# A graph network's value sweep: its gathered rows kept in DRAM, its four weighted one-hots dealt to three engines anew

## The diff under test

The score sweep's ring is stored, group by group, to a DRAM tensor `rows_h2` by plain DMAs of SyncE (512 KB a group); a gather waits until the group that it overwrites is stored. The value sweep does not gather: SyncE loads the groups back in the same order, the first four before the scores are finished. Of the four weighted one-hots, VectorE makes head 0 for two tiles at a time (plain one-hots times a broadcast weight), ScalarE scales heads 1 and 2, and GpSimd makes head 3 tile by tile with a compare-and-multiply from `iota_f`. GpSimd also copies the weights of a group (before: VectorE) and clears one half of `acc`. VectorE's add of a tile now follows in the tile's own step, where it was two steps behind.

```diff
+        rows_h2 = dram("rows_of_h2_by_position", [P, T * F])
...
-        s_rowsB = [sem("key_rows0"), sem("key_rows1")]
+        s_rows = [sem(f"rows_moved{k}") for k in range(S4)]
+        s_rowsB = s_rows[0:2]
         s_relB = [sem("rel_rows0"), sem("rel_rows1")]
-        s_dloB = [sem("dlo_rows0"), sem("dlo_rows1")]
+        s_dloB = s_rows[2:4]
...
-        rounds = {n: r for r, n in enumerate(("L0h1", "L0h2", "L1C", "L2A", "L2C", "L2D", "L2F", "L3"))}
+        rounds = {n: r for r, n in enumerate(("L0h1", "L0h2", "L1C", "L2A", "L2D", "L2F", "L3"))}
...
+        def copied(i, h):
+            return (2 * (NG // 2) if h < 2 else 2 * G) * 16 + (i + 1) * 16
+        def reloaded(i, h):
+            return copied(G - 1, h) + (i + 1) * 16
...
-            rel_rows("L2A", 1)
+            def rel_row_l2a(i, h):
+                sp.wait_ge(ph("rel_used"), rel_rounds["L2A"] * G * S4 + half_no(i, h) + 1)
+                rows_h = relT_dram[1][tiles_of(i, h), :].rearrange("t e -> (t e)")
+                sp.dma_start(relB[:, h % 2, :], rows_h.partition_broadcast(P)).then_inc(s_relB[h % 2], 16)
+            def rows_out(i, h):
+                sp.wait_ge(s_gath[h], gathered("L2A", i))
+                sp.sem_inc(s_gate, 1)
+                sp.dma_start(rows_h2[:, ds((i * U + h * HU) * F, HU * F)].rearrange("p (k f) -> p k f", f=F),
+                             ring[:, h * HU:(h + 1) * HU, :]).then_inc(s_rows[h], 16)
+            def rows_in(i, h):
+                sp.wait_ge(ph("ring_free"), RING["L2C"] * G * S4 + half_no(i, h) + 1)
+                sp.sem_inc(s_gate, 1)
+                sp.dma_start(ring[:, h * HU:(h + 1) * HU, :],
+                             rows_h2[:, ds((i * U + h * HU) * F, HU * F)].rearrange("p (k f) -> p k f", f=F)).then_inc(s_rows[h], 16)
+            for h in range(S4):
+                rel_row_l2a(0, h)
+                if h >= 2:
+                    rows_out(0, h - 2)
+            with sp.Fori(1, G) as i:
+                for h in range(S4):
+                    rel_row_l2a(i, h)
+                    rows_out(*((i, h - 2) if h >= 2 else (i - 1, h + 2)))
+            for h in (2, 3):
+                rows_out(G - 1, h)
+            for h in range(S4):
+                sp.wait_ge(s_rows[h], copied(G - 1, h))
+            for h in range(S4):
+                rows_in(0, h)
...
+            with sp.Fori(1, G) as i:
+                for h in range(S4):
+                    rows_in(i, h)
...
                         gate(ph("ring_free"), RING[name] * G * S4 + half_no(i, h) + 1)
+                        if name == "L2A" and not (isinstance(i, int) and i == 0):
+                            gate(s_rows[h], copied(i - 1, h))
...
-            gate(ph("scored"), SCORED["L2A"])
-            gathers("L2C", 1, t_h2, F, ring)
+            gate(ph("sm_back"), 4)
+            nc.gpsimd.memset(accf[:, 0:HALF_ACC], 0.0).then_inc(ph("L2C_zeroed"), 1)
+            def tile_weights(i, h):
+                s = h % 2
+                nc.gpsimd.tensor_copy(relw[:, s, :, 0:1], rec[1][:, tiles_of(i, h), 1:2]).then_inc(ph("L2C_weights"), 1)
+                nc.gpsimd.tensor_copy(relw[:, s, :, 1:5], alpha[:, tiles_of(i, h), :]).then_inc(ph("L2C_weights"), 1)
+            def last_head(i, h, nxt):
+                s = h % 2
+                m = half_no(i, h)
+                gate(ph("L2C_weights"), m * 2 + 2)
+                for k in range(HU):
+                    gate(ph("L2C_product"), m * HU + k + 1)
+                    nc.gpsimd.tensor_scalar(ohw[:, k % 4, 3 * P:4 * P], iota_f[:, :], relw[:, s, k, 0:1],
+                                            relw[:, s, k, 4:5], ALU.is_equal, ALU.mult).then_inc(ph("L2C_helped"), 1)
+                    if k == 3 and nxt:
+                        tile_weights(*nxt)
+            tile_weights(0, 0)
+            with pool.Fori(0, G - 1) as i:
+                for h in range(S4):
+                    last_head(i, h, (i, h + 1) if h < S4 - 1 else (i + 1, 0))
+            for h in range(S4):
+                last_head(G - 1, h, (G - 1, h + 1) if h < S4 - 1 else None)
...
-            link(V.memset(accf, 0.0))
-
-            def weighted_one_hots(i, h):
+            link(V.memset(accf[:, HALF_ACC:2 * HALF_ACC], 0.0))
+            def plain_one_hots(i, h):
+                s = h % 2
+                one_hots(ohm[:, s * HU:(s + 1) * HU, :], 1, i, h).then_inc(ph("L2C_plain"), 1)
+            def first_head(i, h, k):
                 s = h % 2
                 m = half_no(i, h)
-                st_ = Steps(dve, ph("L2C_weights"), 0, 0)
-                st_.start = m * 2
-                st_.link(V.tensor_copy(relw[:, s, :, 0:1], rec[1][:, tiles_of(i, h), 1:2]))
-                st_.link(V.tensor_copy(relw[:, s, :, 1:5], alpha[:, tiles_of(i, h), :]))
-                one_hots(ohm[:, s * HU:(s + 1) * HU, :], 1, i, h).then_inc(ph("L2C_plain"), 1)
+                dve.wait_ge(ph("L2C_weights"), m * 2 + 2)
+                dve.wait_ge(ph("L2C_plain"), m + 1)
+                dve.wait_ge(ph("L2C_product"), m * HU + k + 2)
+                V.tensor_tensor(ohw[:, k % 4:k % 4 + 2, 0:P], ohm[:, s * HU + k:s * HU + k + 2, :],
+                                relw[:, s, k:k + 2, 1:2].to_broadcast([P, 2, P]), ALU.mult).then_inc(ph("L2C_onehot"), 1)
             def values_l2c(i, h, nxt):
@@ -1214,21 +1287,20 @@
                     V.tensor_tensor(part, part, ps[:, k % 4, :].unsqueeze(1), ALU.add).then_inc(ph("L2C_added"), 1)
                 for k in range(HU):
-                    dve.wait_ge(ph("L2C_product"), m * HU + k + 1)
-                    V.tensor_scalar(ohw[:, k % 4, 0:P], iota_f[:, :], relw[:, s, k, 0:1],
-                                    relw[:, s, k, 1:2], ALU.is_equal, ALU.mult).then_inc(ph("L2C_onehot"), 1)
-                    if k == 3 and nxt:
-                        weighted_one_hots(*nxt)
-                    if k >= 2:
-                        dve.wait_ge(ph("L2C_added"), m * HU + k - 2 + 4)
-                        add(k - 2)
-                for k in (HU - 2, HU - 1):
+                    if k % 2 == 0 and k < HU - 2:
+                        first_head(i, h, k + 2)
+                    elif k == HU - 2 and nxt:
+                        first_head(*nxt, 0)
                     dve.wait_ge(ph("L2C_added"), m * HU + k + 4)
                     add(k)
+                    if k == 3 and nxt:
+                        plain_one_hots(*nxt)
             link(V.tensor_scalar(flags, bc(deg[1][:, :], 12), 0.0, None, ALU.is_gt))
             dve.sem_inc(ph("flags_ready"), 1)
-            weighted_one_hots(0, 0)
+            dve.wait_ge(ph("L2C_zeroed"), 1)
+            plain_one_hots(0, 0)
+            first_head(0, 0, 0)
             with_next(dve, values_l2c)
...
-                    for hd in range(1, 4):
+                    for hd in range(1, 3):
...
-                pe.wait_ge(s_gath[h], gathered("L2C", i))
+                pe.wait_ge(s_rows[h], reloaded(i, h))
                 for k in range(HU):
-                    pe.wait_ge(ph("L2C_onehot"), m * HU + k + 1)
+                    pe.wait_ge(ph("L2C_helped"), m * HU + k + 1)
+                    if k % 2 == 0:
+                        pe.wait_ge(ph("L2C_onehot"), m * QU + k // 2 + 1)
```

More of the change, by code:

```diff
@@ L289, in gnn_stack @@
         s_scd = sem("scatter_order_done")
-        s_gate = sem("pool_gate")
+        s_gate = sem("gate")
         s_rec = sem("rec_back")
@@ L344, in gnn_stack @@
         ROOTD = float(F) ** -0.5
+        HALF_ACC = NB * 256
         def half_no(i, h):
```

## The computation

```python
alpha = jnp.einsum('ehc,ehc->eh', q[dst], k[src]) / jnp.sqrt(jnp.float32(C))   # the score sweep
amax = jax.ops.segment_max(alpha, dst, num_segments=n)
p = jnp.exp(alpha - amax[dst])
denom = jax.ops.segment_sum(p, dst, num_segments=n) + 1e-16
out = jax.ops.segment_sum(p[:, :, None] * v[src], dst, num_segments=n)         # the value sweep
out = out / denom[:, :, None]
```

## Baseline

| | us |
|---|---|
| time, median of 3 runs (6306.47 to 6312.12) | 6306.6 |
| the profiled execution: its own time / its span | 6324.2 / 6322.4 |
| busy in the span: PE, DVE, ACT, POOL | 3112.5, 3196.4, 1013.7, 4311.9 |
| value sweep: start of its first and of its last matmul (L1866) | 3690.3, 4263.7 |
| score sweep and softmax: first gather for them (L614), first matmul of the value sweep | 3050.4, 3690.3 |

### One profiled run, no edit

How to read it: one execution, slowest core, us unless ns; L and a number is a source line. 1 busy time by engine, 2 the same in 40 slices (tenths; PEclk the granted TensorE clock), 3 DMA queues, 4 the chain that set the end, 5 groups by cost and what they waited for, 6 DMA issues and landing times.

```text
span 6322.4 us, 75370 instructions
## 1 busy us (share of the span) xinstructions
PE 3112.5 (49%) x16552; PEld 2140.9 (34%) x16561; DVE 3196.4 (51%) x6381; ACT 1013.7 (16%) x3725; POOL 4311.9 (68%) x4783
## 2 busy tenths in 40 slices
PE   3434345433335702444777557779766633323333
PEld 2333344423325602443333222224333333322333
DVE  8888322232235842333788888881366653352111
ACT  1121000000000000000355446660000022210000
POOL 1787777767777776776577747750477677736774
PEclk9999999955555555665999879999766655555666
DMA  2212111221123503333222311120344433321222
GB/s 55 62 24 66 41 48 48 47 27 26 26 16 75 110 1 69 79 80 65 65 77 76 74 31 47 47 38 25 93 127 128 110 94 97 98 54 43 51 51 42
DMA packets 238933, 384.52 MB, mean 61 GB/s; under 512 B 98245, under 2 KB 124338, under 8 KB 238770
## 3 DMA queue, kind: packets, MB, share of 16 engines
q0 software_dynamic: 146208, 263.16, 18.9%
q1 hardware_dynamic: 92666, 120.69, 7.2%
HBM read 363.52 MB, written 20.04 MB: 61 GB/s over the span
## 4 chain that ended last, share of the span: by engine, by line
POOL 48%; issue 28%; DVE 11%; PE 7%; DMA 2%; DVEq 1%; POOLq 1%; ACT 0%; SPq 0%; ACTq 0%; PEldq 0%
POOL work L614 36%; POOL rec_by_dst L575 6%; POOL rec_by_src L575 4%; DVE acc L1214 3%; PE ps L1866 2%; PE ps L1899 1%; POOL idx_slot L609 1%; PE ps L1901 1%; PE ps L1694 1%; DVE work L1218 1%; DVE work L715 1%; DVEq L368 1%; DVE work L761 1%; PE ps L1686 0%; DMA work<-t_v,idx_slot 0%
## 5 line engine op out<-in xcount | busy, mean ns | idle before, releaser
L614 POOL DMA_INDIRECT work<-t_v,idx_slot x1248 | 1270.7, 1018 | 366.3 <-issue 332.0
L614 POOL DMA_INDIRECT work<-t_h,idx_slot x1248 | 1217.6, 976 | 442.3 <-issue 324.6
L1629 PE MATMUL ps<-work 128*128 128x128 f32 (+1 forms) x2496 | 659.5, 447 | 718.7 <-DMA work<-t_v,idx_slot 369.2
L1629 PEld LDWEIGHTS ps<-work 128*128 128x128 f32 x2496 | 588.3, 331 | 766.6 <-issue 742.7
L817 DVE TENSOR_TENSOR work<-rec_d,iota_f 128x1024 f32<-128x1024 f32 (+1 forms) x208 | 255.1, 1227 | 649.6 <-PE ps L1629 457.9
L817 DVE TENSOR_TENSOR work<-rec_s,iota_f 128x1024 bf16<-128x1024 f32 x104 | 127.4, 1225 | 804.0 <-PE ps L1629 803.4
L1866 PE MATMUL ps<-work 128*128 128x512 f32 x832 | 436.1, 674 | 155.6 <-DVE work L1218 137.6
L575 POOL DMA_INDIRECT rec_by_src<-sc_rec_s,sc_idx x400 | 427.7, 1069 | 115.5 <-issue 106.3
L614 POOL DMA_INDIRECT work<-t_xl,idx_slot x416 | 413.9, 995 | 120.1 <-issue 111.0
L614 POOL DMA_INDIRECT work<-t_k,idx_slot x416 | 402.8, 968 | 120.1 <-issue 111.0
L575 POOL DMA_INDIRECT rec_by_dst<-sc_rec_d,sc_idx x400 | 403.5, 1009 | 115.5 <-issue 106.7
(11 more groups left out here) (379 smaller groups left out, 5995.1 us busy)
## 6 DMA issues: line engine op xcount, KB each, us to landing
work<-relT_by_dst SPq DMA_DIRECT2D x156, 256.0 KB
work<-t_v,idx_slot POOLq DMA_INDIRECT x1248
work<-t_h,idx_slot POOLq DMA_INDIRECT x1248
work<-relT_by_src SPq DMA_DIRECT2D x52, 256.0 KB
work<-dloT_by_src SPq DMA_DIRECT2D x52, 256.0 KB
work<-loT_src SPq DMA_DIRECT2D x50, 256.0 KB
work<-loT_dst SPq DMA_DIRECT2D x50, 256.0 KB
work<-t_xl,idx_slot POOLq DMA_INDIRECT x416
```

Source lines behind the costliest of these rows:

```text
L614: nc.gpsimd.indirect_dma_start(landing[:, h * HU + k, 0:width], None, table, bass.IndirectOffsetOnAxis(ap=idx_slot[:, h * HU + k:h * HU + ...
L1629: ins = M.matmul(psum_blocks[:, ds(b, 1), 0:width], oh[:, s, :], ring[:, h * HU + k, 0:width].unsqueeze(1), start=False, stop=False)
```

## Measured

Faster: a run takes 1.5% less time than it did.

The changed kernel takes 6212.4 us (6206.58 to 6216.71) against 6309.25 us: a ratio of 0.9846, with a 95% interval of 0.9829 to 0.9863, or 97 us less. The forecast was 64 us less.

What follows compares the result with a forecast made beforehand. VectorE was taken to bound the value sweep: 9.7 us a group, 503 us, 71 less; a halved memset saves a few more, score-sweep gates and stores may cost 5 to 15. Forecast 6245 us, range 6195 to 6305.

Steps and rivals of the forecast that it cites:

- VectorE bounds the sweep: Layer 2's first value sweep: VectorE's adds, single-tile one-hots and plain one-hots come to 489 of 574 us.
- The wait of TensorE for VectorE's one-hots: Value sweep: the prediction said TensorE mostly waits for the one-hots, beside its claim that VectorE bounds.
- ScalarE is close behind: Value sweep: three scalings of 0.389 us make 1.17 us a tile, of 1.38.
- eight one-hots of 0.365 us become four pairs of 0.38 us: Value sweep, VectorE, per group: pair operations estimated between the 128-column and 1024-column rows, 1.52 us in the sum.
- every second add then waits 0.23 us for the one before: Value sweep, VectorE: adds stand back to back, estimated at four times 0.23 us a group, 0.92 in the sum.
- a group would take 9.7 us: Value sweep, VectorE: adds 5.49, plain one-hot 1.23, pairs 1.52, add waits 0.92, registers 0.5; 503 us for the sweep.
- the 0.5 us for registers: Value sweep, VectorE: the last term of the sum for a group, 0.5 us.
- its 71 us: Value sweep: the predicted saving, with the sweep at 503 us.
- gathers leaving the value sweep give nothing: Value sweep: the gathers were not its bound, so nothing is gained directly from their leaving.
- gates and stores cost the score sweep 5 to 15 us: Score sweep, paced by GpSimd's gathers: one more gate per group and 26 MB of stores may cost 5 to 15 us.
- GpSimd's weighted one-hot takes 0.35 to 0.6 us: Value sweep, GpSimd's new operation: 0.35 to 0.6 us, judged by its 128x128 select of 0.294 us.
- The way to a slower kernel that the forecast feared: Value sweep: GpSimd's one-hot over 1.4 us paces tiles at 1.6 us, kernel near 6400 us; slower overall had chance 0.12.

## Looking back

### Why the forecast held in direction and range, and where its reasons failed

**The main cause.** The change took 97 us off a kernel of 6309, nearly all in the value sweep (573.4 to 476.5 us). The main cause is an order of work that it brought along: VectorE makes the head-0 one-hots ahead across the end of a group of eight tiles and adds each tile in its own step. Put into the old kernel alone, with nothing moved off VectorE, that saved 49 us: VectorE was as busy as before (461.2 us, before 465.3) and idle for 64 us of the sweep instead of 110. Storing and reloading the rows saved nothing alone (ratio 1.000), but another 31 us on top of the order (80 us together): a group of gathers occupies GpSimd for 10.26 us, which hid under a group of 11.0 us and stood in the way once a group could take 9.4 (490.4 us over 52 groups). That it is GpSimd's rate, and not VectorE slowed beside gathers, was shown by leaving VectorE's two copies out of the reordered sweep that gathers: 27 us less work, and no gain (6261.3 us). The rest of the 97 us lies in what also went to GpSimd. VectorE's two copies take 0.52 us a group, 27 us in all, and its memset ahead of the sweep fell from 10.7 to 5.4 us. With order, reload, copies and memset, but without the pairs, the kernel took 6201.1 us, against 6225.5 with order and reload alone; copies and memset were not tried apart from GpSimd's head there. The pairs and GpSimd's head gave nothing: with the pairs undone the kernel took 6201.1 us, with the head back on ScalarE (pairs in place) 6207.3 us, against 6212.4 us.

**That VectorE bounds the sweep, at 489 of 574 us busy:** right as far as it went, but the 489 us are rows added up, and instructions overlap: with its copies too, VectorE was busy for 465.3 us. So 110 us, 2.1 us a group, were idle, and the forecast left them unnamed. About 100 us of them were the pause: three adds in a row, of which two wait for the one before (23.0 us in all), a wait ahead of the one-hots for the next group (23.6 us, for which the profile names no cause), and one for TensorE (53.6 us), which itself stood idle at a group's end for about 2 us. About half of the gain was there, and the reload's 31 us hung on it. The wait of TensorE for VectorE's one-hots, 137.6 us, was on a row that the forecast cited. It was read as a sign that VectorE is busy; it was a sign that VectorE does its work in the wrong order.

**That ScalarE is close behind, three scalings of 0.389 us making 1.17 us of a tile's 1.38:** not so. The scalings overlap as well: the row that gives their length has ScalarE busy for 385.3 us, 0.93 us a tile. It did not pace the changed sweep: with all three heads on it the changed kernel was as fast (6207.3 us), so nothing was won by taking one away.

**That eight one-hots of 0.365 us become four pairs of 0.38 us:** this is the step that failed. The pair took 0.42 us, and since consecutive instructions overlap, a single one-hot costs its engine about 0.31 us, from its own start to the add's. Against that, every second add then waits 0.23 us for the one before, 44.9 us in all, as the forecast expected. Together 0.93 us a tile with pairs, 0.92 without. In the forecast's terms the pairs were to spare 1.4 us a group and cost 0.92, a net gain of 25 us over the sweep; they lost 7 (476.5 against 469.2 us with the pairs undone). What they spared of VectorE's busy time, 43.5 us, came back as 49.5 us of waiting.

**That a group would take 9.7 us, by adding up 5.49, 1.23, 1.52, 0.92 and 0.5:** 9.16. Its first three terms, 8.24 us, are durations laid end to end; by overlap VectorE was busy for 7.69 us a group (399.9 over 52). The waits came to 1.48 where it had 1.42, but not as named: the 0.5 us for registers show as no idle time, and in their place VectorE waited 28.6 us, 0.55 a group, ahead of its pairs. Above all the sum has no pause at the group's end. The old sweep had 64 us that no operation of VectorE's filled even by the forecast's way of adding (574 less 489, less 21 for the copies); the new sum let them go without a reason, and without that it could not have come near its 71 us. That the forecast, 64 us less, had the direction and took the 97 us into its range was luck in that part: of what it named as gain, the copies and the memset were left, and the pairs were not.

**That gathers leaving the value sweep give nothing:** true alone (6304.4 us with the reload alone), and false together with the order (31 us). A bound that lies 7% under the present one (10.26 against 11.0 us a group) is the next bound, and a change that lowers the first by 15% meets it.

**That gates and stores cost the score sweep 5 to 15 us:** 536.0 against 537.2 us; they cost nothing that shows. GpSimd's gathers still pace it, at 0.97 us each and 0.27 of issue.

**That GpSimd's weighted one-hot takes 0.35 to 0.6 us:** its median was 0.79 us and its mean 1.03. It paced nothing because 1.03 us lies under the 1.14 us that a tile takes (476.5 us over 416). The way to a slower kernel that the forecast feared, an operation over 1.4 us, was nearer than the forecast had it.

### What to carry to other kernels

When one engine is "busy 85% and bounding", look in its timeline at the missing 15% first: if it repeats at every loop boundary, making the next group's inputs ahead of the last group's outputs may be worth more than moving work to other engines, and adds no work to any. Take the missing part from the time in which the engine ran at all, not from counts times durations: here these overstated VectorE by 45 us of 574 (511 with the copies, against 465.3) and ScalarE by a quarter. Before taking an engine's load off as "not the bound", compare its time per group with the bound that is to be lowered; the reload here was worth 0 or 31 us depending on that alone. Merging two small operations into one pays less, or nothing, when the second of them was hiding a wait.

### What the runs showed of the hardware that was not expected

GpSimd's operation on 128x128 f32 took 0.79 us at its median, and 2.10 us when VectorE's 128x1024 comparison of two SBUF inputs (1.22 us) ran at the same time. GpSimd's timeline, first one operation in that comparison, which started at 3901.69 us, in the changed kernel; then one in the comparison that started at 3899.74 us, with the pairs undone:

```profile
3901.65 2.10 POOL L717 TENSOR_SCALAR work<-iota_f,relw 128x128 f32<-128x128 f32 x1
3899.67 1.87 POOL L717 TENSOR_SCALAR work<-iota_f,relw 128x128 f32<-128x128 f32 x1
```

The first lengthened by 1.31 us, but VectorE's next pair (0.42 us), which has two SBUF inputs as well, fell into it. In the second a single one-hot with one such input followed, and it lengthened by 1.08 us: most of the comparison's 1.22. VectorE's own comparison did not lengthen: 1.220 us, and 1.225 with GpSimd idle (the reload alone). The Trainium skill's GPSIMD Engine Reference, in Specifications, says that GpSimd's SBUF interfaces are shared with VectorE, with contention when a VectorE instruction has two SBUF inputs; the 2.10 us agree, and show that here GpSimd is the one that waits. The same page, under Engine selection, calls one-input elementwise operations on GpSimd "roughly line-rate"; this compare-and-multiply took 0.79 us where VectorE's own took 0.34, so at this small size the trace does not agree.

TensorE's granted clock was 0.92 over the old sweep from 3700 to 4100 us, with gathers as with the reload alone, and 1.00, the 2.4 GHz level, over the same stretch after the change, with the order alone, and with order and reload (0.97 with the order alone and the copies left out). Around 3900 us TensorE stood idle for 2.1 to 2.4 us at a group's end with the reload alone, and 0.5 to 1.0 us at a time after the change. How much of the gain the clock gave back was not tried by itself. An estimate from the rows of before: VectorE waited for TensorE 53 times, at the start of a group, for 0.81 us at the median and 53.6 us in all, so slower matmuls lengthened these waits by about 11 us (53.6 less 53 times 0.81). It had no other wait for TensorE, so by this estimate the clock gave at most a quarter of the 49 us that the order alone saved.
